# Four graph layers on one core: the last stage's bias on TensorE, its residual on VectorE, and ScalarE's edge weights ahead of a split normalisation

## The edit

The bias leaves POOL: VectorE splits it once at the start into a high and a low part of 16 bits (`bhl`), and TensorE multiplies each with a matrix whose elements are 1/128 (`part`), into the bank in which the products with X are then accumulated. VectorE's sum adds X itself instead of POOL's sum of X and bias. On ScalarE the edge weights now come first in a round, then the first tile's norm, the scaled scores, and the second tile's norm.

```diff
@@ tensor
             def neighbours(g, u, weights):
+                eng.wait_ge(L3["y"], at(g, 2))
+                for k in range(2):
+                    mm(b4(PS[:, 4 + u, :]), part[:], bhl[:, k, None, :].to_broadcast([P, GB, P]), start=k == 0, stop=False)
                 eng.wait_ge(L3["al"], at(g))
-                eng.wait_ge(L3["y"], at(g, 2))
                 for b in range(GB):
-                    last = mm(PS[:, 4 + u, cols(b)], weights[:, cols(b)], X[:, g, b, :])
+                    last = mm(PS[:, 4 + u, cols(b)], weights[:, cols(b)], X[:, g, b, :], start=False)
                 last.then_inc(L3["pv"], 1)
...
+            eng.wait_ge(s_bias, 2)
@@ scalar
-            def norm(S, p, h):
+            def norm(S, p, h, tiles=(0, 1)):
...
-                for u in range(2):
+                for u in tiles:
...
             def one_kind(p, live):
...
+                if live(1):
+                    for u in range(2):
+                        edge_weights((p - 1) * 2 + u, WK[:, 6 + u, :], WK[:, 10 + u, :], 2)
                 if live(3):
-                    norm(L3, p - 3, (p - 3) % 2)
-                if live(1):
-                    for u in range(2):
-                        edge_weights((p - 1) * 2 + u, WK[:, 6 + u, :], WK[:, 10 + u, :], 2)
+                    norm(L3, p - 3, (p - 3) % 2, (0,))
                 if live(0):
...
                         copy(WK[:, 6 + u, :], PS[:, u, :], 0.2).then_inc(L3["small"], 1)
+                if live(3):
+                    norm(L3, p - 3, (p - 3) % 2, (1,))
@@ vector
             eng.wait_ge(s_k, 16 * NLAST)
+            eng.tensor_scalar(bhl[:, 0, :], bias_all[:], 1.0, None, ALU.mult).then_inc(s_bias, 1)
+            eng.wait_ge(s_bias, 1)
+            tt(bhl[:, 1, :], bias_all[:], bhl[:, 0, :], ALU.subtract).then_inc(s_bias, 1)
...
-                    eng.wait_ge(L3["xb"], at(g))
+                    eng.wait_ge(G2["norm"], at(g))
...
-                    tt(ln_slots(L3, h)[1][u], PS[:, 4 + u, :], WK[:, 8 + u, :], ALU.add).then_inc(L3["y"], 1)
+                    tt(ln_slots(L3, h)[1][u], PS[:, 4 + u, :], flat(X[:, g]), ALU.add).then_inc(L3["y"], 1)
@@ gpsimd
+            eng.memset(part[:], 1.0 / P)
...
-            def biased(p, live):
+            def second_norms(p, live):
...
-                if p == 0:
-                    eng.wait_ge(s_k, 16 * NLAST)
-                    eng.wait_ge(G2["pv"], ALL)
-                if live(1):
-                    for u in range(2):
-                        g = (p - 1) * 2 + u
-                        eng.wait_ge(G2["norm"], at(g))
-                        eng.wait_ge(L3["y"], at(g, 2))
-                        tt(b4(WK[:, 8 + u, :]), X[:, g], bias_all[:, None, :].to_broadcast([P, GB, P]), ALU.add).then_inc(L3["xb"], 1)
```

More of the change, by code:

```diff
@@ L90, in graph_kernel @@
         bias_all = sb("bias_all", [P, P], F32)
+        part = sb("part", [P, P], F16)
+        bhl = sb("bhl", [P, 2, P], F16)
         ksum = sb("ksum", [P, NG], F32)
@@ L167, in graph_kernel @@
         s_b = sem("s_b")
+        s_bias = sem("s_bias")
         s_ksum = sem("s_ksum")
@@ L186, in graph_kernel @@
         G2 = sems("g2", "e wh pt pv small leaky gmx exp ptev whev rden ht ru neg eu res" + TAIL)
-        L3 = sems("l3", "g e c small lk al pv xb xc" + TAIL)
+        L3 = sems("l3", "g e c small lk al pv xc" + TAIL)
         L3["xc"] = s_out
@@ L925, in one_kind @@
                     eng.preload_act_table(ACT.Sigmoid)
-                if live(3):
-                    norm(L3, p - 3, (p - 3) % 2)
                 if live(1):
@@ L1279, in _ @@
             credit(eng, G2, "pw rstd shift norm")
-            credit(eng, L3, "xb pw rstd shift")
+            credit(eng, L3, "pw rstd shift")
             def ln_rstd(S, p, h):
@@ L1373, in _ @@
                 second_attention(i, lambda k: k <= i)
-            last_rounds(second_power, 3, last_round, 2, biased)
+            last_rounds(second_power, 3, last_round, 2, second_norms)
 _INS = ['x', 'adj', 'L0_gnn_W', 'L0_gnn_a', 'L1_gnn_weight', 'L1_gnn_w_ih', 'L1_gnn_w_hh', 'L1_gnn_b_ih', 'L1_gnn_b_hh',
```

## The computation

```python
def _L3_gnn_ref(hidden, adj, a0, a1, a2, a3, bias):
    h = hidden
    def e_of(a):
        return _leaky(jnp.einsum('bid,bjd->bij', h * a[:, 0], h))   # x >= 0 ? x : 0.2 x
    e0, e1, e2, e3 = (e_of(a0), e_of(a1), e_of(a2), e_of(a3))
    alpha = jnp.where(adj == 1, e0, neg_inf)
    alpha = jnp.where(adj == 2, e1, alpha)
    ...
    alpha = jax.nn.sigmoid(alpha)
    return jnp.einsum('bij,bjd->bid', alpha, h) + bias

x = _layernorm(x + _L0_gnn_ref(x, adj, L0_gnn_W, L0_gnn_a))
x = _layernorm(x + _L1_gnn_ref(x, adj, ...))
x = _layernorm(x + _L2_gnn_ref(x, adj, L2_gnn_W, L2_gnn_a))
x = _layernorm(x + _L3_gnn_ref(x, adj, L3_gnn_a0, ..., L3_gnn_bias))
```

## Baseline

| what | before |
|---|---|
| median of 3 runs | 548.31 us (546.64 to 548.43) |
| the profiled execution, its own time | 547.02 us |
| its span | 545.2 us |
| PE busy | 456.2 us (84%) |
| VectorE (DVE) busy | 436.0 us (80%) |
| ScalarE (ACT) busy | 408.6 us (75%) |
| POOL busy | 322.2 us (59%) |
| mean granted clock of TensorE | 0.919 |

### One profiled run, no edit

One profiled execution on the slowest core, in us unless ns is written; L12 is line 12 of the kernel. 1 busy time (PEld: TensorE's weight loads), 2 busy tenths in 40 slices (PEclk: granted clock), 3 DMA queues, 4 the chain that ended last, 5 costly groups with the idle time before them and its releaser, 6 DMA issues.

```text
span 545.2 us, 10868 instructions
## 1 busy us (share of the span) xinstructions
PE 456.2 (84%) x3131; PEld 314.6 (58%) x3131; DVE 436.0 (80%) x990; ACT 408.6 (75%) x974; POOL 322.2 (59%) x400
## 2 busy tenths in 40 slices
PE   2667999968979999999999799877789996787761
PEld 1555878854535555555555455436678885676661
DVE  2995799994578888888889989885459998777972
ACT  2884788865758888666667698986799999737774
POOL 1000088989746666666666656774104888898772
PEclk9986999988979999999999989996899998786975
DMA  9960004352433323333331000000000000002232
GB/s 226 289 161 1 1 3 78 40 79 51 67 77 59 58 58 59 58 58 58 58 59 19 3 1 0 1 2 0 1 0 2 1 2 1 1 1 59 77 99 80
DMA packets 79633, 26.57 MB, mean 49 GB/s; under 512 B 53472, under 2 KB 79584, under 8 KB 79584
## 3 DMA queue, kind: packets, MB, share of 16 engines
q1 hardware_dynamic: 78096, 25.25, 21.7%
q10 hardware_dynamic: 1488, 0.72, 0.5%
HBM read 9.18 MB, written 4.19 MB: 25 GB/s over the span
## 4 chain that ended last, share of the span: by engine, by line
PE 32%; DVE 20%; POOL 14%; ACT 13%; issue 9%; POOLq 0%; DVEq 0%; ACTq 0%
PE PS L360 31%; DVE WK L961 5%; POOL ipow L1285 5%; DVE stats L971 4%; ACT WK L789 3%; POOL X L1297 3%; ACT WK L773 2%; ACT WK L895 2%; POOL WK L1324 2%; POOL WK L1321 2%; DVE HT L1138 2%; DVE mdif L976 1%; ACT TP L681 1%; ACT WK L681 1%; DVE stats L1170 1%
## 5 line engine op out<-in xcount | busy, mean ns | idle before, releaser
L1285 POOL TENSOR_TENSOR ipow<-pvar,half 128x8 f32<-128x8 f32 x32 | 56.1, 1754 | 140.7 <-DVE pvar L961 140.7
L360 PE MATMUL PS<-TP,HW 128*128 (+1 forms) x432 | 112.8, 389 | 11.3 <-DVE WK L961 10.3
L360 PE MATMUL PS<-WK,CW 128*128 128x512 f16 x432 | 111.0, 385 | 0.0
L1321 POOL TENSOR_TENSOR WK<-HT,WK 128x512 f32<-128x512 f32 x48 | 62.6, 1303 | 57.5 <-ACT WK L824 54.4
L681 ACT ACTIVATE WK<-PS 128x512 f32<-128x512 f32 (+1 forms) x128 | 71.3, 600 | 16.4 <-PE PS L360 11.1
L1324 POOL TENSOR_TENSOR WK<-WK 128x512 f32<-128x512 f32 x48 | 74.1, 1544 | 3.8
L360 PEld LDWEIGHTS PS<-WK,CW 128*128 128x128 f16 (+1 forms) x432 | 43.0, 99 | 53.1 <-issue 3.9
L1148 DVE TENSOR_TENSOR TP<-HT,TP (+1 forms) x48 | 57.3, 1194 | 19.1 <-ACT TP L681 17.7
L360 PEld LDWEIGHTS PS<-TP,HW 128*128 128x128 f16 x432 | 41.1, 99 | 52.9 <-DVE TP L1148 11.6
L1297 POOL TENSOR_SCALAR X<-WK,rstd,shift 128x128 f32<-128x128 f32 x128 | 70.5, 566 | 1.7
L370 PE MATMUL PS<-idf,X 128*128 128x128 f32 x256 | 42.7, 303 | 22.2 <-POOL X L1297 7.8
(11 more groups left out here) (124 smaller groups left out, 1004.2 us busy)
## 6 DMA issues: line engine op xcount, KB each, us to landing
WK<-in_adj_dram SPq DMA_DIRECT2D x16, 256.0 KB, 5.3
X<-in_x_dram SPq DMA_DIRECT2D x16, 256.0 KB, 5.5
out_dram<-WK SPq DMA_DIRECT2D x16, 256.0 KB, 2.3
NP<-TP SPq DMA_TRANSPOSE x48, 3.1
NP<-in_L_gnn_w_ih_dram ACTq DMA_DIRECT2D x1, 192.0 KB, 4.3
NP<-in_L_gnn_w_hh_dram ACTq DMA_DIRECT2D x1, 192.0 KB, 5.7
NP<-in_L_gnn_weight_dram ACTq DMA_DIRECT2D x1, 192.0 KB, 6.8
NP<-in_L_gnn_W_dram ACTq DMA_DIRECT2D x2, 64.0 KB, 3.1
```

Source lines behind the costliest of these rows:

```text
L360: return eng.matmul(o, lhsT, rhs, start=start, stop=stop, skip_group_check=True)
L1285: tt(ipow[:, h, :], pvar[:, h, :], half[:], ALU.pow).then_inc(S["pw"], 1)
L1321: tt(WK[:, 10 + u, :], HT[:, g, :], WK[:, 6 + u, :], ALU.subtract).then_inc(GR["d"], 1)
```

## A guess before measuring

A ring of waits was taken to pace the last stage, with POOL's bias sums delaying its start. 548.3 - 5 (start) - 1 (rounds) - 3 (end) + 0.5 (small operations) gave about 539.8 us, range 536.0 to 545.0.

## Measured

New time over old: 0.9755, so faster.

| what | before | after |
|---|---|---|
| median time | 547.55 us (4 runs) | 534.25 us (4 runs, 533.31 to 534.78) |
| ratio, with its 95% interval | | 0.9755 (0.973 to 0.9781) |
| span of the profiled execution | 545.2 us | 532.0 us |
| POOL busy | 322.2 us | 302.0 us |
| mean granted clock of TensorE | 0.919 | 0.939 |

The account below looks back on a forecast made before the run.

Parts of the forecast that it names:

- both mechanisms: Last stage: POOL's bias sums no longer delay the first shift, and the ring of waits through ScalarE's norm is broken.
- the three gains in the sum: Last stage: 5 us at its start, about 1 us over its rounds, 3 us at its end.
- a cost of 0.5 us: At the start, VectorE gets two small operations, under 0.5 us; added to the sum as 0.5.
- The start of the stage: Last stage: without POOL's bias sums the first power starts 5.0 us earlier; taken as a 5 us gain.
- The rounds: Last stage: with the ring broken, engine loads set a round, saving 0.2 us each, about 1 us in all.
- the load of VectorE: Per round of the last stage: 1.28 + 1.28 + 1.63 + 0.88 and about 0.9 of small operations, 6.0 us.
- The load of ScalarE: Per round of the last stage: 5.4 us.
- The end: End of the last stage: the last edge weights go at once instead of waiting for a norm, 3 us.
- The small operations on VectorE at the start: Two small operations added to VectorE at the start, under 0.5 us.
- The way to the slower side: Last stage: PE stays at the low clock, rounds take 10.5 us, total about 557 us; given little, slower overall 0.04.
- the edge weights of the third pair are free of the late shift: Start of the last stage: they no longer wait for the first shift; the scores' products on PE then hold what they release.
- a ring: Last stage: norm, edge weights, products, sums, statistics, power and shift release another norm; about 12.4 us per two rounds, 6.2 each.

Follow-up runs that it names:

- the same base: Kernel before, with 48 transposing state copies ahead of the last stage replaced by plain copies of the same size; 546.96 us, ratio 0.9997 to the kernel before.

## Looking back

### Why the prediction was right or wrong

The measured gain has two causes, nearly equal and nearly independent. First, POOL's sums of X and bias are gone: with ScalarE's new order in place, putting them back as work that nobody waits for or reads cost 6.4 us, where the whole change on the same base had gained 12.9. Second, ScalarE makes the edge weights ahead of the norm: that order alone, with bias and residual left on POOL, took 6.8 us off. The bias's move alone took 7.1 us off. Direction and both mechanisms were forecast; the time came out at 534.25 us, below the range's end of 536.0, because each of the three gains in the sum was too small and a cost of 0.5 us did not show.

- The start of the stage, forecast at 5 us. The step: with the two pairs of POOL sums gone, the stage's first shift, for which ScalarE's norm and behind it the edge weights waited, comes 5.0 us earlier. It came 5.1 us earlier (489.38 against 494.50), so this holds; keeping the sums as idle work cost 5.0 us at the third pair's statistics. What failed is to take the shift's gain for the gain of the stage: these statistics start 6.9 us earlier. The edge weights, no longer behind the norm, came 8.0 us earlier (489.79 against 497.83). The products with X behind them started 6.8 us earlier, held by TensorE's other work as forecast, and ended 8.2 us earlier (494.08 against 502.28): with the second tile's bias between them they took 2.4 us at the 2.4 GHz level, where they had taken 3.78 at a granted clock of 0.50, the 1.2 GHz level. Of this 1.3 us are given back, since VectorE's last sum now waits for ScalarE's norm of the first pair. This split is read from rows; no run has a part of it by itself. The rows of the timeline before, and then after (start, length in us, engine, operation, in brackets the wait ahead of it and for what):

```profile
490.68 1.78 PE L360 MATMUL PS<-HT,WK 128*128 128x128 f32 x8
...
492.68 1.80 PE L360 MATMUL PS<-HT,WK 128*128 128x128 f32 x8
...
498.50 3.78 PE L360 MATMUL PS<-X,WK 128*128 128x128 f32 x16 [4.02 <-ACT WK L921]
```

```profile
491.70 1.05 PE L363 MATMUL PS<-X,WK 128*128 128x128 f32 x8
...
493.03 1.05 PE L363 MATMUL PS<-X,WK 128*128 128x128 f32 x8
...
495.46 0.69 DVE L1213 TENSOR_TENSOR WK<-PS,X 128x512 f32<-128x512 f32 x1 [0.58 <-ACT WK L901]
```

- The rounds, forecast at 6.0 us after 6.2 before, about 1 us in all: they were 5.99 before and 5.44 after, 1.7 us over the three in the middle. The step that failed is the load of VectorE, added up as 6.0 us. It took 0.9 us for the small operations from rounds in which POOL's sums ran beside them, where one of them takes 0.49 us and not 0.17, and it added lengths although most of VectorE's operations start about 0.08 us before the one ahead ends. With POOL's sums in place and ScalarE's new order the round was 5.76 us, without the sums 5.44; the small operation alone accounts for this 0.32 us (0.50 against 0.17). The load of ScalarE (5.4) was right, and it turned out as full as VectorE.
- The end, forecast at 3 us for the last edge weights, which had waited for a norm: 4.6 us from the sixth to the last pair's statistics. The wait fell away as forecast. The step that failed is that the wait alone was priced and the products behind it were left at their old length. Counted from the sixth pair's statistics, the last products ended 5.7 us sooner (7.0 us behind them, where it had been 12.7), as they too took 2.4 us and not 3.78; 1.0 is given back, since the last sum now waits for ScalarE's norm of the sixth pair. With ScalarE's order alone this stretch already gave 3.8 us, and with the bias's move alone 1.3.

```profile
520.49 0.69 DVE L1213 TENSOR_TENSOR WK<-PS,X 128x512 f32<-128x512 f32 x1 [0.51 <-ACT WK L901]
```

- The small operations on VectorE at the start, 0.5 us: the stages ahead of the last end within 0.2 us of before, so they cost nothing that shows.
- The way to the slower side, a TensorE that stays at the low clock under more work: the opposite came. From 480 to 520 us the granted clock is 0.98 to 1.00, where it had been 0.71 to 1.00. It isn't the added products that keep it up: without them the clock was 1.00 too, and the time 533.23 against 534.09 us. What lets it fall stays open. The waits for edge weights (12.6 us in five before, up to 4.02 us each) are gone with the change, but the rows above show the low clock ahead of the longest of them as well: eight products took 1.78 and 1.80 us where they take 1.05 at the full clock. And with ScalarE's order alone a wait of 2.90 us left the eight products behind it at the full clock (1.05 us). No run put a wait back by itself.

That the edge weights of the third pair are free of the late shift was only half true: the scaled scores still stand behind the first tile's norm, which needs that shift. With POOL's sums kept, VectorE waited 2.70 us for them. With ScalarE's order alone the third pair's products ran at the full clock (1.95 us for the pair), yet its statistics came only 2.2 us earlier: VectorE, not the products, held them, after it had waited 2.37 us for POOL's sum of the second pair and needed 1.27 and 1.31 us for two small operations beside the next sums. The new order does not protect the stage from a late POOL.

### What to carry to other kernels

When a change takes away a wait ahead of TensorE, look at which clock the products behind it ran, and price them at both: here a pair took 3.78 us before and 2.4 after, bias included, and before the change two such pairs stood on the path. Then ask what holds the next step once they are early: here ScalarE's norm took 1.0 to 1.3 us of it back. Add up an engine's round by the distance between starts, and with its neighbours' work as it will be, since two engines may slow each other without any wait in the profile (0.50 us against 0.17 here). And look for a ring through an engine's program order as well as for its load: the order alone took 6.8 us off and showed in no engine's busy share. POOL's sums, worth about as much, showed only where they counted: POOL was busy for 59% of the span, but for 9.7 and 9.4 us of the 10 from 480 and from 490 us.

### What the runs showed of the hardware

VectorE's small subtraction with both inputs in SBUF (`mdif`, 128 x 8) is held until POOL's sum of two SBUF operands beside it ends. Timeline of the kernel before:

```profile
494.66 2.51 POOL L1366 TENSOR_TENSOR WK<-X,bias_all 128x512 f32<-128x512 f32 x2
494.69 1.26 DVE L976 TENSOR_TENSOR mdif<-stats 128x8 f32<-128x8 f32 x1
```

It takes 1.26 us here, one POOL sum's length (two take 2.51), and 0.17 where POOL is idle. A sum of VectorE that reads PSUM and SBUF keeps its 0.69 us beside POOL's (at 527.39 us; the same alone at 532.00), and the statistics with one input keep their 1.63. The Trainium skill, SBUF — State Buffer, section "Who interferes with whom", says that a VectorE instruction with two SBUF inputs contends with a GpSimd instruction that reads SBUF, and one with at most one such input does not. The traces here agree: 0.50 us beside the end of a POOL sum, 1.26 beside a whole one, 0.17 alone.

Neither TensorE's busy share nor the length of the wait ahead told its clock. Without the bias's products the granted clock was 1.00, the 2.4 GHz level, from 510 to 520 us with 6.02 us of matmuls and no wait over 2.0 us; in the kernel before it was 0.71 from 490 to 500 us with 5.98 us of matmuls and a wait of 4.02 us, and there it was low ahead of this wait too. With ScalarE's order alone a wait of 2.90 us was followed by products at the full clock:

```profile
497.71 0.38 PE L359 MATMUL PS<-NP,maskI 128*128 128x512 f16 x1 [2.90 <-DVE WK L1211]
497.92 1.05 PE L359 MATMUL PS<-HT,WK 128*128 128x128 f32 x8
```
